# Layer norm, two-token attention and a gated projection on eight cores: four of the eight own x tiles split into float16 halves by rows and turned by transposing transfers, in place of TensorE transposes

**Profiler page.** One profiled execution on the slowest core, in us unless ns is written; L12 is line 12 of the kernel. 1 busy time (PEld: TensorE's weight loads), 2 busy tenths in 40 slices (PEclk: granted clock), 3 DMA queues, 4 the chain that ended last, 5 costly groups with the idle time before them and its releaser, 6 DMA issues.

```text
span 254.4 us, 4859 instructions; the slowest of 8 cores (251.4 to 254.4 us)
## 1 busy us (share of the span) xinstructions
PE 245.8 (97%) x1702; PEld 149.9 (59%) x1702; DVE 207.4 (82%) x382; ACT 168.6 (66%) x291; POOL 134.6 (53%) x227
## 2 busy tenths in 40 slices
PE   8879999999999899999899999999999999999994
PEld 6678999997988463444344343444344444444594
DVE  0689999999899898699999775879885395999971
ACT  2027669978875994878689099947955938915531
POOL 2230034369400552189495926385575992999910
PEclk9997999999999999999999999999999999999999
DMA  5999979930999999996999469899948100236663
GB/s 98 299 350 274 282 216 281 336 146 3 176 305 153 276 155 178 362 276 191 204 298 291 168 159 337 213 279 169 271 158 301 57 3 0 84 119 190 231 196 136
DMA packets 17448, 52.30 MB, mean 206 GB/s; under 512 B 2192, under 2 KB 2832, under 8 KB 17424
## 3 DMA queue, kind: packets, MB, share of 16 engines
q1 hardware_dynamic: 17424, 51.99, 72.9%
HBM read 47.78 MB, written 4.19 MB: 204 GB/s over the span
## 4 chain that ended last, share of the span: by engine, by line
PE 77%; DMA 9%; POOL 5%; DVE 5%; DVEq 2%; issue 1%; ACT 0%; POOLq 0%
PE z L1451 18%; PE z L1453 18%; PE z L1454 18%; DMA xr<-x_nat 6%; PE tp L1316 6%; PE hb L1336 5%; DVE bn L924 3%; PE red L1408 3%; DMA xo<-x_nat 3%; PE hb L1338 3%; POOL xo L552 2%; DVEq L926 2%; PE z L1462 1%; PE z L1464 1%; PE z L1463 1%
## 5 line engine op out<-in xcount | busy, mean ns | idle before, releaser
L1454 PE MATMUL z<-yt_hi,w_lo 128*128 128x512 f16 (+2 forms) x320 | 104.0, 334 | 0.0
L1453 PE MATMUL z<-yt_lo,w_hi 128*128 128x512 f16 (+2 forms) x320 | 104.0, 334 | 0.0
L1451 PE MATMUL z<-yt_hi,w_hi 128*128 128x512 f16 (+2 forms) x320 | 103.0, 334 | 0.0
L552 POOL TENSOR_TENSOR xo<-xo 128x1024 f32<-128x1024 f32 x16 | 38.6, 2425 | 39.6 <-DVE xo L1081 17.4
L1451 PEld LDWEIGHTS z<-yt_hi,w_hi 128*128 128x128 f16 x320 | 31.1, 99 | 26.6 <-issue 2.5
L1454 PEld LDWEIGHTS z<-yt_hi,w_lo 128*128 128x128 f16 x320 | 31.3, 98 | 25.3
L1453 PEld LDWEIGHTS z<-yt_lo,w_hi 128*128 128x128 f16 x320 | 31.3, 98 | 24.2
L924 DVE BATCH_NORM_STATS2 bn<-xo 128x6 f32<-128x512 f32 x50 | 31.8, 678 | 12.8 <-DMA xo<-x_nat 12.6
L519 POOL TENSOR_SCALAR ve<-mv 128x2 f32<-128x2 f32 (+1 forms) x20 | 7.5, 376 | 51.1 <-DVE mv L927 49.4
L924 DVE BATCH_NORM_STATS2 bn<-xr 128x6 f32<-128x512 f32 x50 | 31.6, 675 | 2.6 <-DMA xr<-x_nat 2.6
L691 ACT ACTIVATE yt_hi<-tp 128x512 f16<-128x512 f32 x32 | 17.7, 593 | 22.4 <-PE tp L1316 22.4
(11 more groups left out here) (144 smaller groups left out, 405.9 us busy)
## 6 DMA issues: line engine op xcount, KB each, us to landing
xo<-x_nat SPq DMA_DIRECT2D x32, 512.0 KB, 10.2
xr<-x_nat SPq DMA_DIRECT2D x32, 512.0 KB, 8.8
w_raw<-w_t SPq DMA_DIRECT2D x16, 512.0 KB, 9.8
xr<-x_t SPq DMA_DIRECT2D x16, 256.0 KB, 4.8
out_t<-xo SPq DMA_DIRECT2D x15, 256.0 KB, 3.4
g<-a_t SPq DMA_DIRECT2D x2, 512.0 KB, 10.9
b_pre<-lora_b SPq DMA_DIRECT2D x1, 320.0 KB, 9.5
b_pre<-lora_b SPq DMA_DIRECT2D x1, 192.0 KB, 11.3
```

The source lines that it names most:

```text
L552: q.tensor_tensor(second, second, first, ALU.add).then_inc(s_fold, 1)
L1451: mm(out, w_hi[:, w, ks], yt_hi[:, k, cols], start=(k == 0 and (start == 0 or f == GROUPS - 1)), stop=False)
L1453: mm(out, w_hi[:, w, ks], yt_lo[:, k, cols], start=False, stop=False)
L1454: mm(out, w_lo[:, w, ks], yt_hi[:, k, cols], start=False, stop=False)
```

**Old kernel.**

- median of 3 runs: 257.0 us
- the profiled execution's own time: 256.22 us
- its span, slowest of 8 cores: 254.4 us
- spans of the 8 cores: 251.4 to 254.4 us
- TensorE (PE) busy: 245.8 us, 97% of the span
- VectorE (DVE) busy: 207.4 us, 82%
- ScalarE (ACT) busy: 168.6 us, 66%
- GpSimd (POOL) busy: 134.6 us, 53%
- transfers of the one issuing queue: 51.99 MB, 72.9% of 16 engines' span
- chain that ended last: PE 77%, DMA 9%, POOL 5%, DVE 5%

**Reference program.**

```python
def _layernorm(x, axis=-1, eps=1e-05):
    m = jnp.mean(x, axis=axis, keepdims=True)
    v = jnp.var(x, axis=axis, keepdims=True)
    return (x - m) / jnp.sqrt(v + eps)

# x (2, 2048, 2048) float32; W_base (2048, 2048); lora_A (8, 2048, 16), lora_B (8, 16, 2048)
def reference(x, W_base, b_base, W_router, b_router, lora_A, lora_B):
    xn = _layernorm(x)
    # attention over the batch of two, one position l of the last axis at a time
    q = jnp.transpose(xn, (2, 0, 1))
    scores = jnp.einsum('lnc,lmc->lnm', q, q) / 2048 ** 0.5
    prob = jax.nn.softmax(scores, axis=-1)
    s = xn + jnp.transpose(jnp.einsum('lnm,lmc->lnc', prob, q), (1, 2, 0))
    # projection with eight low-rank experts, mixed by a sparsemax router
    base_out = jnp.einsum('bsd,od->bso', xn, W_base) + b_base
    weights = sparsemax(jnp.einsum('bsd,ed->bse', xn, W_router) + b_router)
    h = jnp.einsum('bsd,edr->bser', xn, lora_A)
    expert_out = jnp.einsum('bser,bse,ero->bso', h, weights, lora_B)
    return x + s * jax.nn.silu(base_out + expert_out)
```

**Change tried.** Own tiles 0 to 3 keep their way. For tiles 4 to 7 ScalarE and VectorE make the high and the low float16 half of the normalised tile by rows, in place of the splitting of PSUM banks, into two buffers that share memory with the banks of `g`; SyncE then issues two transposing transfers for each tile, which write `yt_hi` and `yt_lo`. The matmuls that read these tiles wait for the transfers. Tile 1's statistics and normalisation move from VectorE to ScalarE, the scaling of `lora_B` too; tile 0 is normalised by a subtraction and a product, without the factor `nmr`, and comes in four transfers after tile 1's two. The orders of all lists are written anew.

```diff
-    ACT_STATS = [10, 12, 16, 19, 23, 25, 28]
+    ACT_STATS = [1, 10, 12, 16, 19, 23, 25, 28]
-    MIX_AFTER = (6, OWN)
-    DVE_NORMS = 2
+    TURNED = 4
+    DVE_NORMS = 1
...
+        nat = [g[:, 4 * (n + 1):4 * (n + 2), :].rearrange("p f c -> p (f c)").bitcast(F16) for n in range(2)]
+        nat_hi = [part[:, 0:L] for part in nat]
+        nat_lo = [part[:, L:2 * L] for part in nat]
...
         def tp_index(t, k):
-            return NQ * t + k + len([m for m in MIX_AFTER if m <= t])
+            return NQ * min(t, TURNED) + k + (TB if t == OWN else 0)
...
+            def load_first(h, part):
+                cols = slice(part * CH, (part + 1) * CH)
+                place = (own_cols(0), rest_cols(0))[h][:, cols]
+                sp.dma_start(place, x_nat[0][:, h * HL:(h + 1) * HL][:, cols])\
+                    .then_inc(((s_xo[0], s_xr[0])[h], s_x0[h])[part], 16)
             def load_rest(t):
                 before = t - RESTRING
-                if 0 <= before < OWN:
+                if 0 <= before < TURNED:
                     sp.wait_ge(s_tp, tp_index(before, NQ - 1) + 1)
+                elif 0 <= before < OWN:
+                    sp.wait_ge(s_nlo, 2 * (before - TURNED + 1))
...
+            def turn_hi(t):
+                sp.wait_ge(s_nhi, 2 * (t - TURNED + 1))
+                sp.dma_start_transpose(yt_hi[:, :, t * P:(t + 1) * P], nat_hi[t % 2]).then_inc(s_thi[t - TURNED], 16)
+            def turn_lo(t):
+                sp.wait_ge(s_nlo, 2 * (t - TURNED + 1))
+                sp.dma_start_transpose(yt_lo[:, :, t * P:(t + 1) * P], nat_lo[t % 2]).then_inc(s_tlo[t - TURNED], 16)
...
-            load_own(0)
-            load_rest(0)
+            load_rest(1)
             load_own(1)
-            load_rest(1)
+            load_first(0, 0)
+            load_first(0, 1)
+            load_first(1, 0)
+            load_first(1, 1)
             load_a(0)
+            load_b(0)
             load_a(1)
-            load_b(0)
...
+            load_own(7)
             load_w(3, 0)
...
+            load_w(4, 0)
+            turn_hi(4)
+            load_rest(8)
+            turn_lo(4)
             load_rest(9)
+            turn_hi(5)
+            turn_lo(5)
             load_own(10)
...
             load_rest(10)
+            load_own(11)
+            turn_hi(6)
+            turn_lo(6)
+            turn_lo(7)
+            turn_hi(7)
...
+            def rows_hi(t, half):
+                act.wait_ge(s_norm, 2 * (t - DVE_NORMS) + half + 1)
+                if t == TURNED and half == 0:
+                    act.wait_ge(s_alo, 4)
+                if t - 2 >= TURNED and half == 0:
+                    act.wait_ge(s_thi[t - 2 - TURNED], 16)
+                a(nat_hi[t % 2][:, half * HL:(half + 1) * HL], (own_cols(t), rest_cols(t))[half], ACT.Copy).then_inc(s_nhi, 1)
...
+            def rows_lo(t, half):
+                dve.wait_ge(s_nhi, 2 * (t - TURNED) + half + 1)
+                if t - 2 >= TURNED and half == 0:
+                    dve.wait_ge(s_tlo[t - 2 - TURNED], 16)
+                cols = slice(half * HL, (half + 1) * HL)
+                v.tensor_tensor(nat_lo[t % 2][:, cols], (own_cols(t), rest_cols(t))[half], nat_hi[t % 2][:, cols], ALU.subtract)\
+                    .then_inc(s_nlo, 1)
...
+            def turned_tile(t, high, low):
+                for ready in [s_thi[t - TURNED]] * high + [s_tlo[t - TURNED]] * low:
+                    if ready not in landed:
+                        pe.wait_ge(ready, 16)
+                        landed.append(ready)
...
-            transposes(4, 0)
             base(0, 8, 14, half=1)
-            transposes(4, 1)
             base(0, 14, 16, half=1)
             base(1, 0, 4, half=1)
-            transposes(4, 2)
             hidden(3)
-            transposes(4, 3)
-            transposes(5, 0)
             reduce(0)
...
```

More of the change, by code:

```diff
@@ L148, in build @@
         s_xr = [sem(f"s_xr{k}") for k in range(RESTRING)]
+        s_x0 = [sem(f"s_x0_{h}") for h in range(2)]
         s_a = [sem(f"s_a{j}") for j in range(2)]
@@ L166, in build @@
         s_lo = sem("s_lo")
+        s_nhi = sem("s_nhi")
+        s_nlo = sem("s_nlo")
+        s_thi = [sem(f"s_thi{t}") for t in range(TURNED, OWN)]
+        s_tlo = [sem(f"s_tlo{t}") for t in range(TURNED, OWN)]
         s_ssq = sem("s_ssq")
@@ L376, in _ @@
             load_own(2)
+            load_rest(2)
             load_w(1, 0)
-            load_rest(2)
-            load_w(1, 1)
+            load_rest(5)
             load_own(3)
+            load_own(4)
+            load_own(5)
             load_rest(3)
             load_vectors()
-            load_own(4)
+            load_rest(4)
             load_w(2, 0)
             load_w(2, 1)
-            load_rest(4)
-            load_rest(5)
+            load_rest(6)
+            load_own(6)
+            load_w(3, 1)
@@ L425, in _ @@
             load_own(21)
+            load_rest(19)
             load_rest(22)
+            load_rest(20)
+            load_rest(21)
             load_own(22)
+            load_own(24)
+            load_own(23)
+            load_rest(23)
             load_w(5, 0)
-            load_rest(23)
+            load_rest(25)
+            load_w(5, 1)
+            load_own(25)
             load_rest(24)
-            load_rest(25)
-            load_own(23)
-            load_own(25)
             load_rest(26)
-            load_w(5, 1)
@@ L451, in _ @@
             load_w(7, 1)
             load_xt(1)
+            load_w(6, 1)
+            load_w(7, 0)
+            load_xt(4)
+            load_xt(3)
+            load_xt(0)
+            load_xt(5)
+            load_xt(6)
+            load_xt(7)
             load_xt(8)
[L454 to L457, removed]
             load_xt(9)
             load_xt(2)
-            load_xt(4)
-            load_xt(10)
             load_xt(11)
             store(2)
-            store(1)
@@ L465, in _ @@
[L465 to L471, removed]
-            store(9)
[L473 to L479, removed]
+            load_xt(12)
+            load_xt(15)
+            store(3)
+            load_xt(10)
+            store(7)
+            store(0)
+            load_xt(13)
@@ L480, in _ @@
+            store(5)
+            store(8)
+            load_xt(14)
+            store(1)
+            store(9)
             store(10)
             store(6)
+            store(4)
+            store(12)
+            store(11)
             store(14)
+            store(13)
             store(15, 0)
@@ L519, in factors @@
                 step(q.tensor_scalar(ve[:, c], mv[:, c, 1], EPS, None, ALU.add))
-                if own:
+                if own and t >= DVE_NORMS:
                     step(q.tensor_scalar(nmean[:, c], mv[:, c, 0], -1.0, None, ALU.mult))
@@ L557, in put_together @@
                 if f == 0:
-                    pool.wait_ge(s_lo, tp_index(OWN - 1, NQ - 1) + 1)
+                    pool.wait_ge(s_lo, NQ * TURNED)
+                    for turned in s_thi + s_tlo:
+                        pool.wait_ge(turned, 16)
                 wait_own_free(pool, y_tile(f))
@@ L608, in _ @@
             put_together(10)
+            add_x(0)
+            add_x(1)
             add_x(2)
@@ L611, in _ @@
             add_x(4)
+            add_x(5)
+            add_x(6)
             put_together(11)
@@ L632, in aug_hi, with lora_b_scale @@
                 a(a_hl[:, 4 * j:4 * j + 4, 0, 0:ER], a_raw[:, 4 * j:4 * j + 4, :], ACT.Copy, scale=scale[:, 0:1]).then_inc(s_ahi, 1)
+            def lora_b_scale(part):
+                act.wait_ge(s_b[part], 16)
+                if part == 0:
+                    act.wait_ge(s_scale, 1)
+                cols = b_pre[:, 0:WRING * P] if part == 0 else b_pre[:, WRING * P:HL]
+                a(cols, cols, ACT.Copy, scale=unscale[:, 0:1]).then_inc(s_bpre, 1)
             def squares(b, h):
@@ L760, in _ @@
             hidden_out(0)
+            normalise(1)
+            tile_hi(1, 0)
+            tile_hi(1, 1)
             tile_hi(1, 2)
             tile_hi(1, 3)
-            normalise(2)
             weights_hi(1, 0)
@@ L776, in _ @@
             tile_hi(3, 0)
+            weights_hi(2, 0)
+            normalise(4)
+            rows_hi(4, 0)
+            rows_hi(4, 1)
             tile_hi(3, 1)
             tile_hi(3, 2)
-            normalise(4)
-            weights_hi(2, 0)
             tile_hi(3, 3)
-            tile_hi(4, 0)
+            normalise(5)
+            rows_hi(5, 0)
+            weights_hi(2, 1)
+            rows_hi(5, 1)
             diff_squared(0)
-            weights_hi(2, 1)
             diff_squared(1)
             hidden_out(2)
[L787 to L791, removed]
             hidden_out(3)
-            tile_hi(5, 1)
-            tile_hi(5, 2)
             normalise(6)
+            rows_hi(6, 0)
+            rows_hi(6, 1)
             normalise(7)
-            tile_hi(5, 3)
+            rows_hi(7, 0)
+            hidden_out(4)
             mixed_hi(0)
[L799 to L803, removed]
+            rows_hi(7, 1)
```

(123 more changed lines are left out.)

228 lines of the change are left out of this document (99 added, 129 removed).

**Forecast.** TensorE was taken to bound the kernel where the change acts, 50 to 80 us. 7.0 us off it, about 3 us given back by later start, transfers and VectorE's tail, left 4 us: 253.0 us, range 247.5 to 260.0.

**Outcome.** Slower: a run takes 5.7% more time than it did.

The changed kernel takes 272.19 us (median, 270.38 to 273.45) and the kernel before 257.17 us on the same chip: a ratio of 1.0572 [1.0531, 1.0612], slower by 5.7% where faster by 1.6% was forecast. Executions in which one die ran at a lower clock than the other, or that lie over 1.5% above the fastest of the same kernel, are left out of every time given here.

What follows compares the result with a forecast made beforehand.

Steps and rivals of the forecast that it cites:

- Removing 64 transposes, 7.0 us: On TensorE, busy throughout 50 to 80 us: sixteen banks of transposing matmuls at 0.44 us each go, 7.0 us less.
- The start, priced at 2 us and "partly covered by fillers": At the start: tile 0, behind tile 1's 1 MB, starts the transposes perhaps 2 us later, partly covered by fillers.
- ScalarE and VectorE "about even": On ScalarE and VectorE: making halves by rows replaces making them by banks, with about even work.
- The transposing transfers, no cost beyond 6 us of pushed-back x tiles: Eight transfers take about 17 us; 10.7 us idle from 50 to 70 us absorbs part, some 6 us delays x tiles.
- The forecast's own strongest way to the slower side: Transposing transfers at a third of copies' rate hold the queue some 50 us: about 264 us; slower side's chance 0.29.
- VectorE's tail, 4 us of an earlier TensorE: At the end VectorE waits 1.38 and 2.23 us for gates, so can take only some 4 us of earlier TensorE.

**Why the prediction of a gain was wrong.**

**The main cause.** Forecast was 253 us, measured 272.19 us beside 257.17 us. The larger part of the loss is not the turning by transfers but what came with it: a new start, work moved to ScalarE, halves made by rows and a new order of all lists. With the transposing transfers left out altogether, the halves being written in place, the kernel still took 266.01 us where the kernel before took 256.65 us and the changed one 271.0 us on the same chip. So 5.0 us are the transfers' and 9.4 us are lost without them (4.0 and 7.0 us in the mean span of the eight cores, which varies less). Since TensorE then has some 7.0 us less to do, the rest of the change costs some 16 us and gives 7.0 back. In the first 60 us, before any tile of 4 to 7 is used, TensorE is busy for 48.9 us in place of 56.4 and VectorE for 40.9 in place of 49.1; the last product of tile 3 ends at 70.5 us in place of 60.8, transfers or none (69.9 us without).

**Removing 64 transposes, 7.0 us: the count held, the worth did not.** The transposes are gone from the page (1638 matmuls in place of 1702). Still, TensorE's busy time is 247.0 us where it was 245.8. Matmuls at half the clock last longer: behind TensorE's waits for operands this gives 5.1 us of the 7.0 back (6.8 us lost to that clock in place of 1.7), in the fillers at the start another 1.7 us, and the last 1.4 us the records don't settle. The step took it that TensorE, full from 50 to 80 us, would stay full there. It did not: from 50 to 60 us it is busy for 7.4 of 10 us.

**The start, priced at 2 us and "partly covered by fillers": about the right size. What failed most is what the sum has no term for.** The first projection comes at 30.3 in place of 29.4 us with four banks of tile 1 still undone, some 2.7 us. The moved statistics and the new orders were put at nothing, and behind the first projection another 9 us are lost: the first product with `lora_B` comes 2.35 us later than before although 15 banks of transposes (6.6 us) and one product (2.8 us) fewer stand ahead of it, 11.7 us behind on comparable work. Of the 9 us, 3.9 us are waits of TensorE for low halves of tiles 1 to 3; 1.7 us are 3.4 us at a granted clock of 0.50 behind the longest of these waits; the other 3.4 or so, short gaps and 0.7 us of waits for ScalarE among them, aren't told apart. It isn't tile 0's place in the queue as such: with its four transfers first again, and no turning, VectorE started at 5.1 to 7.2 us by core in place of 10.5 to 12.5, stood 3.9 us later on, and the time was 265.0 us against 266.0. Nor is it tile 3's halves alone: made earlier, they removed a wait of 2.2 us, and one of 4.35 us for ScalarE's copy of tile 2's product with `a_hl` followed at 66.3 us. That copy comes at 57.1 us in the kernel before and at 67.2 us in the changed one, where ScalarE has taken over tile 1's statistics and normalisation and does the row halves of tiles 4 and 5 first. VectorE makes the last low halves of tile 3 at 59.62 us in place of 52.45. It is busy for 9.6 and 9.9 us of the 10 in the two stretches from 50 to 70 us (9.8 and 9.2 before), so it had next to no room there to make up for what it did not do before 40 us. The reading, argued from these rows, is that the lists of ScalarE and VectorE, not TensorE, bound this stage now; which part of the new order does it was not isolated.

**ScalarE and VectorE "about even": true in total, not in place.** Without turning VectorE's busy time is 202.9 us and ScalarE's 177.2 (207.4 and 168.6 before), and tile 1's work, some 4.5 us on VectorE, went from the one to the other. But ScalarE's is 40.4 us of the first 60 in place of 35.2.

**The transposing transfers, no cost beyond 6 us of pushed-back x tiles: about the right size, mostly by another way.** They cost 5.0 us, and the wait that all eight cores have is for tile 7, 2.4 to 4.5 us. SyncE spends 5.65 + 3.38 + 3.82 + 2.95 + 7.45 + 4.43 + 2.42 = 30.1 us on the eight instructions and issues nothing else meanwhile. ScalarE's last row half of tile 7 and SyncE's timeline in the changed kernel:

```profile
80.89 1.05 ACT L748 ACTIVATE g<-xr 128x1024 f16<-128x1024 f32 x1
...
57.66 5.65 SPq L357 DMA_TRANSPOSE yt_hi<-g  x1
...
64.39 3.38 SPq L361 DMA_TRANSPOSE yt_lo<-g  x1
...
77.04 7.45 SPq L357 DMA_TRANSPOSE yt_hi<-g  x1
84.53 4.43 SPq L361 DMA_TRANSPOSE yt_lo<-g  x2
89.01 2.42 SPq L357 DMA_TRANSPOSE yt_hi<-g  x1
```

Tile 7's high half, ready at 81.9 us, is issued last, behind the low one, which is ready at 84.7 us: it goes at 89.0 and lands at 94.06 us. TensorE stands 4.16 us for it on the slowest core and then runs 3.4 us at half the clock, together 5.9 us. The x tiles come later too: between the slowest cores, a first late load goes at 126.8 in place of 120.2 us without turning, another at 175.0 in place of 166.0. How much of the 5.0 us is theirs isn't shown. The forecast's own strongest way to the slower side, 264 us from transfers at a third of the rate that delay the attention sums, was near in how long the queue is held (30 us, 50 reckoned) and wrong on the rate: plain copies of the high halves landed in 7.4 us at the median, the transposing ones in 7.5.

**VectorE's tail, 4 us of an earlier TensorE: not tested by any run,** since TensorE was not earlier. Late in the kernel the loss was elsewhere: on the slowest core TensorE waits 4.1 us at 190 us for a gate, the activated output that ScalarE makes from a PSUM bank, and 6.8 us at half the clock follow; no other core of that execution has this wait. Without turning, core 7 loses nothing behind the first product with `lora_B` (175.0 us where 175.1 were due) and core 6, the slowest, loses 5.3 us at two waits of 1.8 and 1.9 us and the slow clock behind. Giving the attention sums an earlier place on GpSimd and ScalarE brought loads forward by 7 us and no time (267.4 and 268.2 us). The account of the two slowest cores is 11.7 us early and 12.5 us late, less 7.0 us, which is the 17.2 us between spans of 254.4 and 271.6 us.

**What to carry to other kernels.**

Work taken off the engine that is full pays only as long as its suppliers keep it full: before counting the gain, read in the same stretch how much slack the engines have that take the work over (VectorE had 0.2 of 10 us from 50 to 60 us) and what their lists put behind it. A change that also rewrites the start and all orders has to be priced stage by stage, by the arrival of the first real product and of a mark further on. A wait of TensorE costs more than itself if a slow clock follows, as behind the 2.16 us at 58 us.

**What was not expected of the hardware.**

Behind the waits of 2.16, 4.16 and 4.09 us, TensorE ran at its lower level, 1.2 in place of 2.4 GHz, for 3.4, 3.4 and 6.8 us, which loses 1.7, 1.7 and 3.4 us more. Stretches of the changed kernel, the first from its start, where TensorE waits 5.62 us for tile 0 and then runs fillers:

```profile
9.00:16.00 7.00, 3.61 (x18) 2.60 (x19) 2.93 (x5) 4.75 (x12) 0.37 (x2) 0.51 0.98 307
...
60.30:63.70 3.40, 3.34 (x16) 2.40 (x17) 3.40 (x5) 3.40 (x5) 1.85 (x1) 0.50 1.44 161
...
94.40:97.80 3.40, 3.39 (x9) 1.20 (x10) 0.00 (x0) 1.59 (x5) 1.01 (x1) 0.50 0.77 159
...
193.40:200.20 6.80, 5.75 (x14) 2.09 (x15) 6.19 (x8) 4.98 (x9) 2.35 (x1) 0.50 1.03 387
```

The last three are (3.4 + 3.4 + 6.8) / 2 = 6.8 us against 1.7 us in the kernel before, which has one such stretch of 3.4 us, from 19.4 us on, behind a wait of 1.42 us. That TensorE is at 1.2 GHz cold and at 2.4 GHz busy is stated by the Trainium skill (TensorE: Matmul & The Clock Gate, Part 1: The HAM clock gate), and the 0.50 of these rows agrees.

A transposing transfer within SBUF holds the issuing engine: 2.0 to 7.5 us for 512 KB, where a copy of the same bytes held it for 0.6 to 4.1 us, and eight copies in all 16.0 us in place of 30.1. A plain load of half an x tile, 512 KB too, held it for 0.33 to 2.39 us in the changed kernel. The landing was no later for it (7.5 against 7.4 us for the high halves, 5.1 against 7.6 for the low ones), and some 250 bytes to a packet are moved either way (34247 packets with copies, 34375 with transposing transfers).

Chips differ: in one of the four sets of runs, each with its own run of the kernel before, the granted clock fell to 0.81 in stretches and the kernel before took 278.37 us in place of 256.65 to 257.31. There the kernel without turning lost 1.4% to the kernel before, where it lost 3.2% on the chip at full clock: an order of work is judged differently by a chip with a slower TensorE.
